# Unread 8-bit products on TensorE around the passage between two stages of a sparse GNN kernel

### Which function is being tuned?

```python
# x: 8192 x 256 float32; adj: 8192 x 8192 int32, ones with probability 0.000244
h = relu(layernorm(x))
s = adj @ h[:, 0]
x = x + relu(h @ w_self.T + s[:, None] * w_neigh.sum(1)[None, :])
h = relu(layernorm(x))
Wh = (h @ W).reshape(n, 4, 64)
e = leaky_relu(sl[:, :, None] + sr.T[None], 0.2)   # sl, sr: Wh with a_l, a_r, by head
e = where(adj + eye > 0, e, -inf)
x = x + elu(softmax(e) applied to Wh)
```

### What was edited?

TensorE gets additional products of 128x512 8-bit values, with weights and data from the constant packing weights. Each writes a whole PSUM bank, and nobody reads what it leaves there. They are issued ahead of waits: 10 before the wait for the last adjacency half, 6 before the last tile's extras are spread, 4 before each of the last two transposes of the second normalized rows, 40 at the start of stage two and 10 after stage two's first scatter. Two waits are added: for the copy of the first features out of the bank p_cnt at the start, and for the last search of the bank p_pack before the forty.

```diff
@@ tensor_fill_lists
             pe.wait_ge(weights_set, 1)
 
+            def stay_busy(bank, times):
+
+                for _ in range(times):
+                    nc.tensor.matmul(bank[:], pack_w[:, 0, :], pack_w[:, 0:4, :], start=True, stop=True)
+            pe.wait_ge(h0_copied, 1)
+
...
             def spread_extras(k, r):
                 t = num(k, r)
+                if t == TILES - 1:
+                    stay_busy(p_cnt, 6)
                 wait_alone(pe, map_step, (t + 1) * ST)
...
             def turn_second(k, r):
                 t = num(k, r)
+                if t >= TILES - 2:
+                    stay_busy(p_pack, 4)
                 pe.wait_ge(g_ready, t + 1)
...
                     n = 2 * t + s
+                    if n == 2 * TILES - 1:
+                        stay_busy(p_cnt, 10)
                     pe.wait_ge(adj_in[n % HALVES], (n // HALVES + 1) * 16)
@@ tensor_attend_tiles
                 last.then_inc(scattered, 1)
+                if t == 0:
+                    for _ in range(10):
+                        nc.tensor.matmul(p_pack[:], pack_w[:, 0, :], pack_w[:, 0:4, :], start=True, stop=True)
...
                 last.then_inc(mixed, 1)
+            pe.wait_ge(searched, TILES)
+            for _ in range(40):
+                nc.tensor.matmul(p_pack[:], pack_w[:, 0, :], pack_w[:, 0:4, :], start=True, stop=True)
             run_pairs(pe, (scatter, 0), (spread, 1), (mix_direct, 1), (mix_edges, 1))
```

### Where does the old version spend its time?

The page is one execution under the profiler, slowest core; times in us unless marked ns, Lnnn a source line. Parts: engine busy times, 40 slices in busy tenths (PEclk is TensorE's granted clock), DMA queues, the critical chain, the costliest instruction groups (busy, mean ns, idle before and its releaser), DMA issues.

```text
span 956.9 us, 14241 instructions
## 1 busy us (share of the span) xinstructions
PE 727.3 (76%) x3537; PEld 470.6 (49%) x3538; DVE 710.5 (74%) x2972; ACT 342.8 (36%) x1225; POOL 345.3 (36%) x417
## 2 busy tenths in 40 slices
PE   1267787777777678777877777778766599999996
PEld 1024554545454445444544454445445466666664
DVE  5666777767667767776777677767775399999997
ACT  1023344334333433443334333433344244444442
POOL 1013223322322332232222322232222777777770
PEclk9998898999889988989898999889987599999999
DMA  9999999999999999999999999999911466666662
GB/s 288 409 422 419 418 422 424 420 421 424 422 423 419 423 420 408 419 415 421 408 405 406 413 401 409 409 402 412 411 65 40 133 168 176 182 180 181 173 181 67
DMA packets 67699, 321.97 MB, mean 336 GB/s; under 512 B 12984, under 2 KB 46867, under 8 KB 51232
## 3 DMA queue, kind: packets, MB, share of 16 engines
q1 hardware_dynamic: 44160, 293.88, 75.6%
q0 software_dynamic: 13056, 17.43, 7.9%
q10 hardware_dynamic: 10400, 9.74, 3.2%
HBM read 306.09 MB, written 17.07 MB: 338 GB/s over the span
## 4 chain that ended last, share of the span: by engine, by line
DMA 62%; DVE 13%; PE 13%; issue 6%; SPq 2%; POOL 2%; ACT 1%; ACTq 0%; POOLq 0%; DVEq 0%
DMA big<-in_adj_dram 59%; PE p_pack L717 10%; DVE big L1183 2%; SPq L266 2%; DVE big L1200 2%; DVE big L1193 2%; DMA big<-row_table,lists 2%; POOL big L992 2%; DMA x_rows<-in_x_dram 1%; DVE big L1147 1%; ACT big L1077 1%; DVE big L1143 1%; PE p_row L704 1%; DVE big L1139 1%; DVE p_cnt L1174 1%
## 5 line engine op out<-in xcount | busy, mean ns | idle before, releaser
L717 PE MATMUL p_pack<-big,pack_w 128*128 128x512 fp8e5 x1024 | 290.0, 431 | 149.8 <-DMA big<-in_adj_dram 137.5
L319 POOL DMA_INDIRECT h0g<-h_table,nbr x192 | 191.5, 997 | 478.5 <-ACT nbr L562 402.9
L717 PEld LDWEIGHTS p_pack<-big,pack_w 128*128 128x128 fp8e5 x1024 | 99.6, 103 | 290.1 <-issue 204.4
L992 POOL DMA_INDIRECT big<-row_table,lists x144 | 143.9, 999 | 65.3 <-issue 45.8
L390 DVE MAX8 tops<-p_pack 128x8 f32<-128x256 f32 x128 | 48.9, 423 | 135.4 <-PE p_pack L717 135.2
L530 ACT ACTIVATE nbr<-keys 128x1 uint32<-128x1 f32 x64 | 13.0, 203 | 355.0 <-DVE keys L425 355.0
L704 PE MATMUL p_row<-w_gat_and_heads,big 128*128 128x264 f32 x256 | 69.4, 395 | 0.6 <-ACT rows L606 0.6
L680 PE MATMUL p_u<-wselfT,big 128*128 128x256 f32 x256 | 68.8, 392 | 0.0
L590 ACT ACTIVATE big<-x_rows,nm,rs 128x256 f32<-128x256 f32 x64 | 38.4, 600 | 64.1 <-DVE nm L502 63.1
L653 PEld LDWEIGHTS p_u<-beyond,mapT 128*128 128x128 f32 x256 | 49.2, 241 | 19.3 <-issue 8.0
L1052 PE MATMUL p_u<-big 128*128 128x256 f32 x192 | 48.7, 397 | 6.4 <-DVE big L1183 6.3
(11 more groups left out here) (156 smaller groups left out, 1370.7 us busy)
## 6 DMA issues: line engine op xcount, KB each, us to landing
big<-in_adj_dram SPq DMA_DIRECT2D x128, 2048.0 KB, 18.3
row_table<-rows ACTq DMA_DIRECT2D x64, 132.0 KB, 9.6
big<-row_table SPq DMA_DIRECT2D x32, 264.0 KB, 3.1
x_rows<-in_x_dram SPq DMA_DIRECT2D x8, 1024.0 KB, 12.8
out_dram<-big SPq DMA_DIRECT2D x32, 256.0 KB, 2.9
h0g<-h_table,nbr POOLq DMA_INDIRECT x192, 6.3
big<-row_table,lists POOLq DMA_INDIRECT x144, 3.1
big<-in_L_gnn_w_self_dram ACTq DMA_DIRECT2D x1, 256.0 KB, 5.0
```

Source lines behind the costliest of these rows:

```text
L319: nc.gpsimd.indirect_dma_start(out=h0g[r][:, j:j + 1], out_offset=None, in_=h0_dram[:, :], in_offset=bass.IndirectOffsetOnAxis(ap=nbr[r][: ...
L717: last = nc.tensor.matmul(p_pack[:], pack_w[:, block_no, :], low_bytes(n % HALVES)[:, i, :], start=(block_no == 0), stop=(block_no == BLOC ...
L992: nc.gpsimd.indirect_dma_start(out=dst, out_offset=None, in_=row_dram[:, :], in_offset=bass.IndirectOffsetOnAxis(ap=lists[r][:, n:n + 1], ...
```

### How fast was the old version?

| what | value |
|---|---|
| time, median of 3 runs (lowest to highest) | 956.58 us (953.85 to 958.44) |
| profiled execution: time, span | 958.69 us, 956.9 us |
| busy share of the span: PE, DVE, ACT, POOL | 76%, 74%, 36%, 36% |
| HBM traffic over the span | 338 GB/s |
| last adjacency half packed from | 706.83 us |
| granted TensorE clock, 660 to 680 us | 0.91 |
| granted TensorE clock, 720 to 730 us | 0.72 |
| granted TensorE clock, 740 to 760 us | 0.50 |
| granted TensorE clock, 780 to 900 us | 1.00 |

### What happened to the run time?

New time over old: 0.9963, so close to no change.

The changed kernel takes 952.10 us (median of 12 runs, 949.84 to 953.14); measured beside it, the kernel before takes 956.25 us. The ratio is 0.9963, 95% interval 0.9950 to 0.9975: a gain of about 0.37%, 3.5 us by the ratio and 4.15 us by the medians. The ratio is taken over fast runs alone, without one of the kernel before's 12 runs, which took 1686.2 us.

The account below looks back on a forecast made before the run. Bounds: the chain from the last adjacency load to the last table row, partly at TensorE's half clock, then stage two's gathers. Savings of 4.7 and about 2 us, some 6.5, less half a microsecond: 956.6 - 6.0 = 950.6 us, between 947.0 and 955.0.

Parts of the forecast that it names:

- The passage between the stages: From the last packing of stage one to the last written table row: 4.7 us saved in sum.
- 1.6 us for the packing: Last packing of stage one: eight 8-bit products take 1.96 us in place of 3.57 us at the higher clock.
- 2.2 us for the float32 work: Float32 work from 718.76 to 725.37 us, 6.6 us long: 3.6 us by the clock ratio, but only 2.2 us counted saved.
- 0.9 us for the last table product: Last table product at the end of stage one, 1.99 us long: gives back 0.9 us.
- what I took off because weight loads and issue would not speed up in full: Float32 work: the clock ratio gave 3.6 us left of 6.6 us; only 2.2 us was counted as saved.
- so I expect the clock to stay at its higher level: TensorE's longer gaps: added products of about 0.245 us each fill them, so its clock stays high.
- its 2 us: Start of stage two: about 2 us can be won, limited by gathers at about 1.3 us each, then by VectorE's pace.
- The wait of GpSimd for TensorE: Stage two's gathers lost only 0.77 us to TensorE: an idle time of 1.07 us in place of 0.30 us.
- The strongest way to a slower time: Forty products at low clock need 18 us in the 11.39 us gap, delaying the first scatter about 7 us; about 959 us; slower: 0.07.
- late products: Dummy products that end late: half a microsecond taken off the forecast gain.

### Why was the prediction right in direction and too high in size?

The prediction was 950.6 us within 947.0 to 955.0 us; the kernel took 952.10 us. The forecast gain was 6.0 us, the measured one 3.5 us by the ratio and 4.15 us by the medians. The largest chance, 0.56, was put on a gain over 0.5%, and 0.37 on what came: the gain was 0.37%.

**The main cause is TensorE's clock, and it is shown.** In the stretches that the change covers, TensorE's work ran at 2.4 GHz more often than before: at the start of stage two the granted clock was 0.50 from 740 to 760 us before the change, and after it 1.00 from 740 to 750 us and 0.66 from 750 to 760 us. With the products left in place, with their weight loads and waits, but each cut from 512 columns to one, the kernel took 955.27 us, the time of the kernel before (ratio 1.0004, interval 0.9991 to 1.0017). With 512 columns the ratio was 0.9963. So neither the added instructions nor their order nor the waits bring the gain; keeping TensorE at work in its idle times does. The clock's two levels, 1.2 and 2.4 GHz, are seen in the rows: eight packing products in 3.57 us and in 1.96 us. The Trainium skill's page "TensorE: Matmul & The Clock Gate", Part 1, says that the throttled clock is the default and that activity releases it. The trace agrees: the first scatter, TensorE's first work in stage two, took 1.09 us behind forty full products (8.81 us of work) and 1.94 us behind forty of one column (1.16 us of work, then 9.54 us idle).

**The passage between the stages: right mechanism, term too large.** I had counted 4.7 us saved from the last packing of stage one to its last table row: 1.6 us for the packing, 2.2 us for the float32 work behind it and 0.9 us for the last table product. In the first profiles of the two kernels the passage, from the last packing to stage two's first table gather, fell by 3.51 us, from 33.99 to 30.48 us. The packing gave its 1.61 us and the last product its 0.86 us. The float32 work gave 1.1 us instead of 2.2 us, because the clock was still low behind a 2.00 us gap, in the six products meant to hold it. Where the clock held there, in the changed kernel's second profile, that work took 3.48 us in place of 6.6 us and the passage 28.45 us. So the terms were not too large for the clock's two levels, and what I took off because weight loads and issue would not speed up in full was not needed; the clock was not at the level that I gave it.

**The step that failed: I read one execution as the kernel.** The step was that the clock is always low at these places before the change and always high after it. The sentence "so I expect the clock to stay at its higher level" held for the places behind the ten and behind the second group of four, but not behind every gap. And the losses that I took from the trace of before are not there in every execution. The same code of before, profiled again, needed 32.29 us for the passage instead of 33.99 us: its last table product ran at the high clock (1.13 us in place of 1.99 us), which is about half of the difference, and the float32 work ahead of it ended at the high clock too. With products of one column the last packing ran at the high clock once, and the passage took 30.80 us. Over the profiled executions, the passage without full products in stage one averages (33.99 + 32.29 + 30.80 + 33.28) / 4 = 32.59 us, and with the change's products there (30.48 + 28.45 + 30.63) / 3 = 29.85 us. The difference is 2.7 us where I had 4.7 us; with so few executions it is an estimate.

**Stage two: the limit was right, its 2 us too many.** I had said that the gathers, at 1.3 us each, allow about 2 us, and that VectorE sets the pace behind that. (The two terms, 4.7 and 2 us, make 6.7 us; I wrote some 6.5 us.) From the first placed rows to the end, it took (208.11 + 209.59 + 208.53 + 208.48) / 4 = 208.68 us without full products in stage two and (207.55 + 207.92 + 206.42) / 3 = 207.30 us with those of the change, a gain of 1.4 us. The wait of GpSimd for TensorE went, as forecast. In the changed kernel's second profile VectorE then waited 1.57 us for the gathers of the fifth pair; from 780 to 900 us it was busy for 115.1 of 120 us before the change and for 115.0 us after it. And the clock still fell at the start of stage two in both profiles of the changed kernel, behind a gap of about 2 us: the first sum of weighted rows took 3.76 and 3.60 us, and stage two 207.55 and 207.92 us. In the two executions where that sum took 1.96 and 1.98 us, one with the products of stage two alone and one with more products, stage two took 206.42 and 206.60 us, 2.1 to 2.3 us less than the 208.68 us, which is about what I had counted. That the clock alone makes this difference is not shown.

**The two parts add up.** With the products of stage one alone the ratio was 0.9976 (interval 0.9966 to 0.9986), with those of stage two alone 0.9983 (0.9969 to 0.9996); 0.9976 x 0.9983 = 0.9959, within the interval of the whole change. 2.7 + 1.4 = 4.1 us from the traces agrees with the 4.15 us between the medians; with the changed kernel's own two profiles for stage two, 0.9 us, it is 3.6 us, next to the ratio's 3.5 us. How the gain divides between the stages is known only as well as these intervals.

**Forty products did not come late.** The strongest way to a slower time that I had named put forty products at the start of stage two at the low clock, 18 us in a gap of 11.39 us. They took 8.81 us and ended 1.4 us before the first rows were placed. With the products of stage two alone, where the last table product ahead of them ran at the low clock, they took 9.43 us and were still in time. The ten behind the first scatter can come late: at the low clock, in that same execution, they took 4.47 us and held the second scatter back by about 0.7 us, where I had set aside 0.5 us for late products. Stage two was none the longer there (206.42 us).

**What stays open.** Whether filling the two remaining gaps makes the kernel faster still: with 8 more products in each, both stretches of its one profile ran at the high clock and the ratio was 0.9959 (0.9943 to 0.9975), which does not tell it from the change. Why the same gap drops the clock in one execution and not in the next was not tried.

### What carries over to other kernels?

Where an engine's clock depends on what it did just before, a profile is one execution of several possible ones: read the same gap in many places or several profiles before a term of the sum is taken from it, and count it at its mean. Products that nobody reads can pay if they lie in a wait that another engine or a load ends, and if they end before that wait does; a control with the same instructions and hardly any work in them tells the effect of the work from that of added instructions, waits and order. Where another queue feeds a stage, a faster TensorE gains only until the wait for that queue is the one that ends last.

### What did the runs show of the hardware that was not expected?

The same idle time of TensorE was followed by either clock. Of the packings that the trace of the first profile of before lists singly between 100 and 700 us, none of more than 70 behind less than 2 us of idle time took over 2.2 us, 22 of 32 behind 2 to 3.25 us did, and all 4 behind more. Two of them, from TensorE's timeline in that profile, behind the same 2.48 us:

```profile
314.30 1.96 PE L717 MATMUL p_pack<-big,pack_w 128*128 128x512 fp8e5 x8 [2.48 <-DMA big<-in_adj_dram]
...
356.22 2.92 PE L717 MATMUL p_pack<-big,pack_w 128*128 128x512 fp8e5 x8 [2.48 <-DMA big<-in_adj_dram]
```

These are counts of this kernel's pattern, not a limit: in other profiles single packings took over 2.2 us behind less: 3.37 us behind 1.62 us with more products, 3.49 us behind 1.82 us in the second profile of the unchanged kernel, and 3.00 us behind 1.88 us with the products of stage one alone. The Trainium skill's page "TensorE: Matmul & The Clock Gate", Part 1, also says that the same kernel shows different numbers of slow products from run to run, and says it of the kernel's start. The trace shows the like in the middle of a kernel: behind a gap of 2.00 us in one execution of the changed kernel and of 1.99 us in the next, the six products took 2.66 and 1.46 us. The times fit this: the three kernels without full products in stage one spread over 4.2 to 5.6 us (952.83 to 958.10 us in 29 runs, 953.55 to 957.79 us in 12 and 951.69 to 957.26 us in 12), the three with them over 2.5 to 3.3 us (952.20 to 954.80 us in 12, 949.84 to 953.14 us in 12 and 950.05 to 952.59 us in 6).

Forty products of one column, each with its weight load, took 1.16 us in all, 29 ns each; behind them TensorE was idle for 9.54 us, and its next work ran at the low clock (1.94 us in place of 1.09 us).
